# Attention in two parts around the experts, and the combining sum inside the second part

## The chip, the cores and the metric

The kernel runs on one core of a Trainium2 chip. The metric is the device time of one execution in microseconds; here it is the median of three runs. Names of engines in views: PE is TensorE (PEld its weight loads), DVE is VectorE, ACT is ScalarE, POOL is GpSimd, SP is SyncE, which here issues nearly all DMAs.

## What is computed

A layer norm feeds two branches, and both are added to the input. One is causal attention with 16 heads of 16 over 4 sequences of 2048 tokens of width 256, the other a mixture of 8 experts of which each token uses two.

```python
xn = _layernorm(x)
x = x + attn(xn, w_qkv, w_o) + ffn(xn, gate_w, gate_up_proj, down_proj)

# attn, per head
scores = q @ k.T / sqrt(d_model)           # causal
out = softmax(scores) @ v                  # then the heads side by side, @ w_o

# ffn
routing = softmax(hidden @ gate_w.T); topk_weights, topk_indices = top_k(routing, 2)
gate, up = split(hidden @ gate_up_proj[e]) # for each expert e
out = sum over e of routed[:, e] * ((silu(gate) * up) @ down_proj[e])
```

## The kernel before, in words

The program has four stages, each a block of instruction streams for the engines with a barrier of all engines at its end.

`layernorm_qkv` (to about 190 us) normalizes the tokens, makes queries, keys, values and router logits, and stores the first two in DRAM.

`attention` (to 1676 us) runs 16 groups: a group is one sequence and four of its heads. A group has 40 steps (`STEPS`), a step being one block of 512 query columns (a chunk, `c`) against one tile of 128 keys (`kt`). In each step PE makes four score tiles, ACT their exps (line 1311), POOL cuts the diagonal ones (the masks, line 1096), and two steps later (`LAG`) PE multiplies by the values (line 1394). Since the exps need each query's maximum, PE makes all scores a second time ahead of need, in 72 units, and DVE reduces them (line 1147); `timetable()` fixes at which step each unit, fold, shift and evacuation stands, and units of the next group begin at step 18 of a group. A fold goes through POOL, PE and ACT, and SP sends its result as a shift row into the query operand (line 901). After the last key tile of a chunk ACT copies it out (the evacuation, line 1282), and SP stores it and its row sums in DRAM (lines 914 and 916). PE, DVE and ACT work in program order, so an instruction that waits holds back all behind it on its engine.

Other work is laid into the steps. GpSimd and VectorE pick each token's experts and number slots in groups 0 to 2. From group 3 to 15 POOL sends every token's row, with its slot's address, to `slot_d`, sorted by expert (`place`, line 984; tiles of 128 tokens, five a group, two sends each), and splits the experts' weights into two float16 parts (`split_weights`, lines 1083 to 1087; 16 chunks in groups 3 to 14), which are stored over values that are no longer needed.

`experts` (to 2090 us) takes 72 tiles of 256 slots: PE transposes the rows (line 1667), makes gate and up (line 1679) and the down product (line 1692); ACT and DVE stand between; ACT copies y (line 1596), and POOL scatters it by token (line 1575) into `y_d`, one plane for each of a token's two experts. From tile 8 on, each tile also carries the output projection of 128 tokens of attention (line 1703), divided by its sums (lines 1621 and 1630) and added to x in `acc`, which stays in SBUF.

`combine` loads for 16 blocks of 512 tokens both planes of `y_d` (line 1757), adds each with its routing weight to `acc` on DVE (line 1768) and stores the block (line 1782).

## Time and profile before

| what | us |
|---|---|
| median of three runs (2164.47 to 2168.62) | 2166.88 |
| the profiled execution | 2164.65 |
| its span, first to last instruction | 2162.9 |
| first evacuation of group 0 | 252.49 |
| last evacuation of attention ends | 1676.20 |
| first instruction of Combine | 2090.00 |
| PE busy in the span | 1916.1 (89%) |
| DVE busy | 1629.3 (75%) |
| ACT busy | 1552.7 (72%) |

The shares are means over stages with different limits; what a change in one of them is worth is to be read from the windows of that stage. A line of the view of windows gives, for a stretch, the busy time of each engine with its number of instructions, then the granted clock of PE (1.00 is full), the share of time the DMA engines were busy, and GB/s. A line of the timeline gives start, length, engine, line, operation, output and inputs, and in brackets how long the engine had been idle and what released it; neighbours of one kind are merged (x8), and the length is then that of all of them.

### The profile page before, as it was taken

How to read it: one execution, taken by the hardware profiler on the slowest of the kernel's cores; microseconds unless marked ns; L12 is line 12 of the kernel's file. 1: busy time of each engine (PE TensorE's matmuls, PEld its weight loads, DVE VectorE, ACT ScalarE, POOL GpSimd, SP SyncE). 2: the span in 40 equal slices, each digit the busy share in tenths (PEclk: the TensorE clock that was granted, in tenths of full speed). 3: DMA queues.
4: the chain of work that ended last, by engine and by line, in shares of the span. 5: the costliest groups of instructions: out<-in, count | busy, mean ns of one | idle time of the engine just before them, and what ended most of it. 6: DMA issues, size and time to landing. Idle time of an engine off the chain costs nothing. (4 is left out here: it accounts for less than half of the span.)

```text
span 2162.9 us, 55759 instructions
## 1 busy us (share of the span) xinstructions
PE 1916.1 (89%) x20908; PEld 881.8 (41%) x20909; DVE 1629.3 (75%) x2034; ACT 1552.7 (72%) x3212; POOL 699.6 (32%) x1012
## 2 busy tenths in 40 slices
PE   5996799999999999999999999999999799999940
PEld 2553233333333333333333333333323688878840
DVE  6776998988898889988899889988882333333347
ACT  3663488888888888888888888888889454555520
POOL 4442212131333323343233343433333233333320
PEclk9997799999999999999999999999999899999975
DMA  4884434213132231422313223132110545555549
GB/s 160 254 251 124 101 124 146 82 23 63 37 77 43 67 73 36 85 45 65 72 37 80 46 69 83 34 80 50 58 46 24 174 125 172 156 169 157 173 137 355
DMA packets 153830, 224.50 MB, mean 104 GB/s; under 512 B 22017, under 2 KB 108302, under 8 KB 153616
## 3 DMA queue, kind: packets, MB, share of 16 engines
q1 hardware_dynamic: 126928, 160.57, 29.2%
q0 software_dynamic: 13056, 33.65, 4.4%
q10 hardware_dynamic: 13632, 27.34, 3.3%
q8 instruction: 145, 2.38, 0.5%
q14 instruction: 69, 0.57, 0.1%
HBM read 125.39 MB, written 97.66 MB: 103 GB/s over the span
## 5 line engine op out<-in xcount | busy, mean ns | idle before, releaser
L1311 ACT ACTIVATE prob<-pS 128x512 f32<-128x512 f32 (+3 forms) x2560 | 1204.6, 534 | 210.9 <-PE pS L1373 174.0
L1147 DVE TENSOR_REDUCE part_max<-pM 128x2 f32<-128x1024 f32 (+1 forms) x1024 | 1161.9, 1187 | 117.7 <-PE pM L1345 95.9
L1394 PE MATMUL pO<-prob,v_op 128*32 128x256 f32 (+1 forms) x9216 | 710.9, 380 | 26.8 <-ACT oT_sb L1282 26.5
L1373 PE MATMUL pS<-q_op,k_op 50*128 50x512 f16 (+3 forms) x2560 | 529.4, 355 | 40.1 <-ACT prob L1311 39.9
L1345 PE MATMUL pM<-k_op,q_op 48*128 48x512 f16 (+3 forms) x2560 | 486.3, 354 | 40.0 <-DVE part_max L1147 29.1
L1373 PEld LDWEIGHTS pS<-q_op,k_op 50*128 50x128 f16 x2560 | 149.3, 93 | 546.0 <-ACT prob L1311 466.5
L1096 POOL TENSOR_SCALAR_AFFINE_SELECT prob<-prob 128x512 f32<-128x512 f32 x256 | 163.9, 640 | 615.9 <-ACT prob L1311 606.7
L1394 PEld LDWEIGHTS pO<-prob,v_op 128*32 128x32 f32 x9216 | 183.5, 108 | 334.7 <-issue 172.4
L1679 PE MATMUL pGU<-xgT,v_low 128*128 128x256 f16 x1728 | 204.2, 276 | 12.9 <-ACT xgT L1590 12.0
L1679 PEld LDWEIGHTS pGU<-xgT,v_low 128*128 x1728 | 166.4, 99 | 53.1 <-issue 28.5
L1590 ACT ACTIVATE xgT<-pXT 128x1024 f16<-128x1024 f16 x72 | 73.7, 1024 | 139.6 <-PE pXT L1667 127.2
L1345 PEld LDWEIGHTS pM<-k_op,q_op 48*128 48x128 f16 x2560 | 131.2, 95 | 77.4 <-DVE part_max L1147 54.2
L984 POOL DMA_INDIRECT slot_d<-rows,slots x128 | 132.0, 1031 | 79.4 <-POOL rows L982 45.6
L1649 DVE TENSOR_TENSOR hid_parts<-hid,hid_parts 128x512 f16<-128x512 f32 x72 | 49.9, 693 | 142.2 <-ACT hid_parts L1609 142.2
L1150 DVE TENSOR_REDUCE part_max<-pM 128x4 f32<-128x512 f32 (+1 forms) x128 | 122.3, 956 | 33.6 <-PE pM L1351 31.4
L1351 PE MATMUL pM<-cover,pick 64*128 64x128 bf16 (+1 forms) x2048 | 128.2, 206 | 0.0
L1646 DVE SCALAR_TENSOR_TENSOR hid<-pGU,hid_scale,gate 128x512 f32<-128x512 f32 x72 | 54.0, 749 | 95.5 <-ACT gate L1603 60.0
L1351 PEld LDWEIGHTS pM<-cover,pick 64*128 64x128 bf16 x2048 | 102.0, 97 | 53.6 <-issue 3.0
L1575 POOL DMA_INDIRECT y_d<-y,rows x72 | 70.2, 975 | 146.2 <-ACT y L1596 132.8
L1692 PE MATMUL pY<-v_low,hid_parts 128*128 x864 | 106.7, 273 | 4.3 <-DVE hid_parts L1649 4.3
L1575 POOL DMA_INDIRECT y_d<-y,xg x72 | 70.2, 975 | 123.8 <-ACT y L1596 112.5
L966 POOL TENSOR_SCALAR shift_s<-shift 128x16 f32<-128x16 f32 x64 | 16.4, 257 | 259.3 <-issue 228.0
(167 smaller groups left out, 1393.6 us busy)
## 6 DMA issues: line engine op xcount, KB each, us to landing
slot_d<-clear ACTq DMA_DIRECT2D x36, 514.0 KB, 3.6
split_d<-parts SPq DMA_DIRECT2D x64, 256.0 KB, 2.6
rows<-xn_d SPq DMA_DIRECT2D x64, 256.0 KB
ys<-y_d SPq DMA_DIRECT2D x32, 512.0 KB, 10.9
q_op<-split_d SPq DMA_DIRECT2D x96, 128.0 KB, 4.4
k_op<-split_d SPq DMA_DIRECT2D x96, 128.0 KB, 7.6
rows<-slot_d SPq DMA_DIRECT2D x36, 257.0 KB
xg<-slot_d SPq DMA_DIRECT2D x36, 257.0 KB
```

Of the source, the lines that this page charges most:

```text
L984: nc.gpsimd.indirect_dma_start(slot_d, bass.IndirectOffsetOnAxis(slots[:, tile, rank:rank + 1].bitcast(U32), 0), rows.of[q][:, rank, :], None,
L1096: nc.gpsimd.affine_select(out=tri, in_=tri, compare_op=ALU.is_ge, fill=0.0, base=0, pattern=[[0, GH], [1, P]], channel_multiplier=-1).then ...
L1147: nc.vector.tensor_reduce(part_max[c % 2][:, :, pairs[0], qt % QT, slot], pM[bank][:, :, 0:w], AX.X, ALU.max).then_inc(bank_read[bank], 1)
L1150: nc.vector.tensor_reduce(part_max[c % 2][:, :, :, qt % QT, slot], pM[bank][:, :, 0:PAIRS * w].rearrange("p a (i k) -> p a i k", k=w), AX. ...
L1311: nc.scalar.activation(prob[s % RING][:, h, w0:CH], pS[score_bank(GH * s + h)][:, w0:CH], ACT.Exp, scale=kappa).then_inc(exp_done, 1)
L1345: last = nc.tensor.matmul(pM[bank][:, par, x * w:(x + 1) * w], q_op[v][rows, i, qt * P:(qt + 1) * P], k_op[v][rows, i, k0:k0 + w], start=T ...
L1351: last = nc.tensor.matmul(pM[bank][:, par, (x + 1) * w - P + half * HALF:(x + 1) * w], ops.pick[rows, half, :], ops.cover[rows, half, half ...
L1373: nc.tensor.matmul(pS[score_bank(GH * s + h)][:, w0:CH], k_op[u][rows, i, kt * P:(kt + 1) * P], q_op[u][rows, i, c * CH + w0:(c + 1) * CH] ...
L1394: last = nc.tensor.matmul(pO[h * VW:(h + 1) * VW, w0:w1], v_op[u][:, kt, h, :], prob[s % RING][:, h, w0:w1], start=kt == 0 and x == 0, sto ...
L1575: nc.gpsimd.indirect_dma_start(y_d, bass.IndirectOffsetOnAxis(xg[n % XG][:, h, D:D + 1].bitcast(U32), 0), y[n % YR][:, h, :], None, bounds ...
L1679: last = nc.tensor.matmul(pGU[u][:, side, f, :], ffn.part(e, c, w, side * FF + f * P, P), xgT[u][:, x, c, :], start=c == 0 and (w, x) == T ...
L1692: last = nc.tensor.matmul(pY[:, h, :], hid_parts[u][:, x, c, h * P:(h + 1) * P], ffn.part(e, c, w, 2 * FF, D), start=c == 0 and (w, x) == ...
```

## The change

Attention runs in two calls: groups 0 to 11 (the first three sequences), then `experts`, then groups 12 to 15. What was shared by the groups and must outlive the first call (maxima, shifts, semaphores) moves into `AttentionState`. Rows and weight chunks, which were spread over groups 3 to 15, are now sent in groups 3 to 11 (7 or 8 tiles and up to 3 chunks a group, at more steps).

A slot's row gets a column more: the token's routing weight, already times the scale of y. ACT copies y in two halves, each scaled by that column. `experts` projects 48 tiles of tokens instead of 64 and stores x plus projection in DRAM (`part_d`).

`combine` is gone. In groups 12 to 15 SP loads a block's partial rows and its two planes of y (four blocks a group), POOL adds the first plane and DVE the second, each in two halves of 128x512, and SP stores the block. The last four blocks take x instead of partial rows; they stay in SBUF, and the output of the last sequence is projected inside the last group, chunk by chunk: SP loads the stored attention rows and their sums back, DVE inverts and multiplies (`share`), PE projects, DVE adds (`add_rows`), SP stores. Of the last chunk, three quarters of the heads come from DRAM and the last quarter straight from SBUF, after the last evacuation. For that the value operand's padding columns are all one, so that the sums of a head stand in 16 rows.

```diff
-ROW = D + 1
+ROW = D + 2
...
+SPLIT_STEPS = [[13, 15], [17, 19], [27, 29]]
+CHUNK_STEPS = [LAG, LAG + 1, 20]
...
+HELD = GROUPS - HGS
+HELD_BLOCKS = HELD // HGS * T // BLK
...
+    ROW_TILES[ROWS_FROM + _t * (HELD - ROWS_FROM) * P // TOK].append(_t)
+SEND_STEPS = [(4, 6), (8, 10), (12, 14), (16, 18), (20, 22), (24, 26), (28, 30), (32, 34)]
+ROWS_STEPS = [1, 1, 1, 1, 12, 16, 20, 24]
...
+JOIN_STEPS = [4, 6, 12, 14, 16, 18, 24, 26]
+SECOND_STEPS = [6, 8, 14, 16, 18, 20, 26, 28]
+JOIN_LOADS = [36, 3, 8, 15]
+JOIN_STORES = [10, 18, 22, 30]
+JOIN_RING = JT
...
+BACK_STEPS = [16, 20, 30, 32]
+SHARE_STEPS = [24, 25, 34, 36]
+PROJECT_STEPS = [26, 29, 36]
+ADD_STEPS = [28, 30, 37]
+ROWS_OUT_STEPS = [30, 33, 39]
...
+CHUNKS_AT = {3: [0, 1], 4: [2], 5: [3, 4], 6: [5], 7: [6], 8: [7], 9: [8, 9], 10: [10, 11, 12], 11: [13, 14, 15]}
...
+                    nc.gpsimd.memset(v_op[:, :, :, HD:VW], 1.0)
...
+            def load_join(m):
+                q = m % JOIN_RING
+                if m >= JOIN_RING:
+                    sp.wait_ge(joined, 2 * (m - JOIN_RING + 1))
+                    sp.wait_ge(out_stored[q], 16 * (m // JOIN_RING))
+                sp.dma_start(join.base(m), join.part_t[m] if m < HELD_BLOCKS else join.x_t[m]).then_inc(join_loaded[q], 16)
+                for rank in range(2):
+                    sp.dma_start(join.ys[q][rank], join.y_t[rank, m]).then_inc(join_loaded[q], 16)
+
+            def store_join(m):
+                sp.wait_ge(joined, 2 * (m + 1))
+                sp.dma_start(join.out_t[m], join.base(m)).then_inc(out_stored[m % JOIN_RING], 16)
...
+            def load_share(c, heads, stored, back):
+
+                sp.wait_ge(o_stored[c % 2], STORES * stored)
+                n, cols = heads.stop - heads.start, slice(c * CH, (c + 1) * CH)
+                rows_of, half = slice(heads.start % HALF_HEADS * HD, heads.start % HALF_HEADS * HD + n * HD), heads.start // HALF_HEADS
+                sp.dma_start(join.o[c][rows_of, half, :], o_d[heads, :, bass.ds((BATCH - 1) * T + c * CH, CH)]).then_inc(back, 16)
+                sp.dma_start(join.sums[c][rows_of, half, :], sums_d[1][heads, cols].unsqueeze(1).to_broadcast([n, HD, CH])).then_inc(back, 16)
...
+            def store_rows(c):
+                sp.wait_ge(rows_out, 2 * (c + 1))
+                sp.dma_start(join.out_t[HELD_BLOCKS + c], join.base(HELD_BLOCKS + c)).then_inc(out_stored[c], 16)
...
+                sp.wait_ge(o_copied, NCH * GROUPS)
+                for x in range(GH):
+                    at = HALF + x * HD
+                    sp.dma_start(join.o[NCH - 1][at:at + HD, 1, :], oT_sb[1][x * VW:x * VW + HD, :]).then_inc(share_back[NCH], 16)
+                sp.wait_ge(rows_out, 2 * NCH - 1)
+                sp.dma_start(join.out_t[NBLK - 1][:, 0:JT // 2, :], join.base(NBLK - 1)[:, 0:JT // 2, :]).then_inc(out_stored[NCH - 1], 16)
...
+                    nc.gpsimd.tensor_copy(rows.of[q][:, :, D + 1:ROW], weights[:, :, tile:tile + 1]).then_inc(row_named, 1)
+                    wait_alone(pool, row_named, 2 * tile + 2, passed)
...
+            def join_blocks():
+
+                for m in range(NBLK):
+                    q, base = m % JOIN_RING, join.base(m)
+                    wait_alone(pool, join_loaded[q], 48 * (m // JOIN_RING + 1), passed)
+                    for half in range(2):
+                        cols = slice(half * JT // 2, (half + 1) * JT // 2)
+                        yield nc.gpsimd.tensor_tensor(base[:, cols, :], base[:, cols, :], join.ys[q][0][:, cols, :], ALU.add
+                                                      ).then_inc(summed, 1)
...
+            def join_second():
+
+                for m in range(NBLK):
+                    q, base = m % JOIN_RING, join.base(m)
+                    for half in range(2):
+                        cols = slice(half * JT // 2, (half + 1) * JT // 2)
+                        dve.wait_ge(summed, 2 * m + half + 1)
+                        yield V.tensor_tensor(base[:, cols, :], base[:, cols, :], join.ys[q][1][:, cols, :], ALU.add
+                                              ).then_inc(joined, 1)
...
+            def share(c, halves, back, count):
+
+                dve.wait_ge(back, count)
+                V.reciprocal(join.sums[c][:, halves, :], join.sums[c][:, halves, :]).then_inc(inverted, 1)
+                shares[0] += 1
+                dve.wait_ge(inverted, shares[0])
+                V.tensor_tensor(join.o[c][:, halves, :], join.o[c][:, halves, :], join.sums[c][:, halves, :], ALU.mult).then_inc(shared, 1)
+
+            def add_rows(c, half):
+
+                number, bank, turn = last_turn(2 * c + half)
+                m, cols = HELD_BLOCKS + c, slice(half * JT // 2, (half + 1) * JT // 2)
+                if half == 0:
+                    dve.wait_ge(joined, 2 * (m + 1))
+                dve.wait_ge(ring_written, number + 1)
+                V.tensor_tensor(join.base(m)[:, cols, :], pM[bank][:, :, 0:D], join.base(m)[:, cols, :], ALU.add).then_inc(bank_read[bank], 1)
+                dve.wait_ge(bank_read[bank], turn + 1)
+                dve.sem_inc(rows_out, 1)
...
+                act.wait_ge(o_copied, NCH * GROUPS)
+                for x in range(GH):
+                    at = HALF + x * HD
+                    act.dma_start(join.sums[NCH - 1][at:at + HD, 1, :], oT_sb[1][x * VW + HD:(x + 1) * VW, :]).then_inc(share_back[NCH], 16)
+                act.wait_ge(rows_out, 2 * NCH)
+                act.dma_start(join.out_t[NBLK - 1][:, JT // 2:JT, :], join.base(NBLK - 1)[:, JT // 2:JT, :]).then_inc(out_stored[NCH - 1], 16)
...
+            def project(c, half, halves, shares):
+
+                number, bank, turn = last_turn(2 * c + half)
+                if halves.start == 0:
+                    ring_free(bank, turn)
+                pe.wait_ge(shared, shares)
+                for i in range(PAR):
+                    q = PAR * half + i
+                    for x in range(halves.start, halves.stop):
+                        last = nc.tensor.matmul(pM[bank][:, i, 0:D], join.o[c][:, x, q * P:(q + 1) * P], w_o_sb[:, x, :],
+                                                start=x == 0, stop=x == KC - 1)
+                if halves.stop == KC:
+                    last.then_inc(ring_written, 1)
...
+                    if where == "last" and s in PROJECT_STEPS:
+                        c = PROJECT_STEPS.index(s)
+                        for half in range(2):
+                            project(c, half, slice(0, KC), c + 1)
...
+        def projecting(n):
+            return not isinstance(n, int) or GI <= n < PROJ_END
...
+            def store_part(m, q):
+                sp.wait_ge(proj_added, FREE + JT * (m + 1))
+                sp.dma_start(part_t[bass.ds(m, 1)].squeeze(0), part[q]).then_inc(part_stored[q], 16)
...
-                nc.scalar.activation(y[r % YR][:, :, :], pY[:, :, :], ACT.Copy, scale=ffn.y_scale[:, 0:1]).then_inc(y_copied, 1)
+                for h in range(HALVES):
+                    last = nc.scalar.activation(y[r % YR][:, h, :], pY[:, h, :], ACT.Copy, scale=xg[r][:, h, D + 1:ROW])
+                last.then_inc(y_copied, 1)
...
-def combine(nc, y_d, weights, acc, out):
...
+            attend(range(0, HELD), None)
+            experts(nc, rows, slot_d, tile_expert, ffn, y_d, ident_h, x, o_d, sums_d, inv_d, w_o_sb, part_d, clear, space)
+            join = Join(nc, throughout, low, v_all.high, part_d, y_d, x, out)
+            attend(range(HELD, GROUPS), join)
```

## Rows read from the trace of the kernel before

**Rows 1.** Windows: busy us and (instructions) of PE, PEld, DVE, ACT, POOL; clock, DMA, GB/s.

```profile
438.00:527.00 89.00, 83.95 (x1030) 28.29 (x1028) 80.28 (x77) 77.24 (x169) 19.01 (x39) 1.00 0.17 26
886.60:976.50 89.90, 84.57 (x1030) 28.53 (x1028) 80.85 (x77) 77.32 (x169) 35.87 (x56) 1.00 0.28 63
1710.00:2070.00 360.00, 349.96 (x3155) 300.34 (x3156) 136.56 (x256) 185.89 (x266) 128.69 (x132) 1.00 0.50 156
2090.00:2162.90 72.90, 0.00 (x0) 0.00 (x0) 53.22 (x128) 0.00 (x0) 0.00 (x0) 0.50 1.00 345
```

**Rows 2.** Chain of work that ended last: its last piece, start and length.

```profile
2158.96 0.40 DVE acc L1768
```

**Rows 3.** Timeline of Experts: reciprocal, down products, one projection and what follows it.

```profile
1688.79 6.55 DVE L1621 RECIPROCAL inv_sums<-sums 128x1024 f32<-128x1024 f32 x1 [53.91 <-DMA sums<-sums_d]
1695.26 0.65 DVE L1646 SCALAR_TENSOR_TENSOR hid<-pGU,hid_scale,gate 128x512 f32<-128x512 f32 x1
1703.51 1.47 PE L1692 MATMUL pY<-v_low,hid_parts 128*128 x12
1732.53 1.48 PE L1692 MATMUL pY<-v_low,hid_parts 128*128 x12
2068.84 1.03 PE L1703 MATMUL pP<-w_o_sb,oT 128*128 128x256 f32 x4
2069.71 2.78 PE L1679 MATMUL pGU<-xgT,v_low 128*128 128x256 f16 x24
2077.57 1.47 PE L1692 MATMUL pY<-v_low,hid_parts 128*128 x12
```

**Rows 4.** Groups by line and form: shape and count, busy us, mean ns, idle before.

```profile
L1596 ACT ACTIVATE y<-pY,y_scale 128x512 f32<-128x512 f32 x72 | 49.0, 680 | 2.7 <-PE pY L1692 2.7
L1603 ACT ACT_TABLE_LOAD x1 | 1.3, 1283 | 0.0
L1213 DVE TENSOR_TENSOR eq<-prb,best 128x512 f32<-128x512 f32 x2 | 1.4, 680 | 0.0
L1027 POOL TENSOR_TENSOR cand<-eq,e_less 128x512 f32<-128x512 f32 x2 | 2.5, 1272 | 0.0
L1096 POOL TENSOR_SCALAR_AFFINE_SELECT prob<-prob 128x512 f32<-128x512 f32 x256 | 163.9, 640 | 615.9 <-ACT prob L1311 606.7 <-PE pO L1394 7.8 <-POOL slots L1065 0.3
```

**Rows 5.** Timeline where groups 0 and 12 begin and where attention ends.

```profile
237.56 0.63 PE L1373 MATMUL pS<-q_op,k_op 50*128 50x512 f16 x2
252.49 0.63 ACT L1282 ACTIVATE oT_sb<-pO 128x512 f32<-128x512 f32 x1
1322.15 0.45 ACT L1311 ACTIVATE prob<-pS 128x128 f32<-128x128 f32 x2 [0.22 <-PE pS L1373]
1322.71 0.39 PE L1373 MATMUL pS<-q_op,k_op 50*128 50x512 f16 x2
1335.18 0.63 ACT L1282 ACTIVATE oT_sb<-pO 128x512 f32<-128x512 f32 x1
1671.66 2.59 ACT L1311 ACTIVATE prob<-pS 128x256 f32<-128x256 f32 x8
1675.60 0.60 ACT L1282 ACTIVATE oT_sb<-pO 128x512 f32<-128x512 f32 x1 [1.35 <-PE pO L1394]
1676.22 1.71 SPq L914 DMA_DIRECT2D o_d<-oT_sb  x4
```

**Rows 6.** Windows of group 0 and a later group, each of four evacuations.

```profile
252.49:343.95 91.46, 85.58 (x1030) 29.21 (x1028) 84.84 (x86) 77.92 (x171) 24.96 (x41) 1.00 0.41 134
1416.09:1505.81 89.72, 84.67 (x1032) 28.42 (x1028) 80.52 (x77) 77.55 (x169) 30.32 (x50) 1.00 0.25 59
```

**Rows 7.** Timeline of VectorE and GpSimd at the start of group 1.

```profile
337.73 0.68 DVE L1218 TENSOR_TENSOR hot<-e_less,first 128x512 f32<-128x512 f32 x1
337.78 1.13 POOL L1096 TENSOR_SCALAR_AFFINE_SELECT prob<-prob 128x512 f32<-128x512 f32 x1 [1.53 <-ACT prob L1311]
```

**Rows 8.** Timeline of the last chunk: a pair of score weight loads.

```profile
1655.26 0.18 PEld L1373 LDWEIGHTS pS<-q_op,k_op 50*128 50x128 f16 x2 [0.41 <-ACT prob L1311]
```

More of the change, by code:

```diff
@@ new lines, in attention, with sb, ps, sem @@
+def attention(nc, groups, state, join, ops, split_d, v_all, o_d, sums_d, slots, tokens, slot_d, clear, rows, xn_d, ends, tile_expert, space, weights, ident, w_largest, w_o, w_o_sb, gate_up, down, stage, ffn):
+    with ExitStack() as ctx:
+        stands = f"_{groups.start}"
+        def sb(name, shape, dt=F32):
+            return ctx.enter_context(nc.sbuf_tensor(name + stands, shape, dt))
+        def ps(name, shape, dt=F32):
+            return ctx.enter_context(nc.psum_tensor(name + stands, shape, dt))
+        def sem(name):
+            return ctx.enter_context(nc.semaphore(name + stands))
@@ L850, in attention, with last_turn @@
                                                                   for kind, rel, n in items(s, "inner"))
+        LAST_TURN = RING_FIRST + RING_PERIOD * (GROUPS - 1) + sum(kind in IN_RING for s in range(NSTEP) for kind, rel, n in items(s, "last")) + 1
+        def last_turn(x):
+            return turn_of(LAST_TURN + x)
         def units_at(s, place, where):
@@ L1720, in step @@
                     down_product(n - 1, 1 - u, expert_of(n - 1))
[L1721 removed]
+                if projecting(n):
                     project(r, k)
```

643 lines of the change are left out of this document (392 added, 251 removed).

## The prediction

> **What bounds the kernel now.** I read the view of engine time by stretches first [rows 1]. Attention fills the program: from 252.49 us, where the first output chunk is copied out, a group takes about 89.7 us, and TensorE, VectorE and ScalarE are all nearly full in it. Experts is bound by TensorE: 349.96 of 360 us. In the last 72.9 us, Combine, the DMA engines are busy all the time (share 1.00, 345 GB/s), TensorE and ScalarE do nothing, and the last sum ends at 2159.36 [rows 2], 3.5 us ahead of the end. So there are three stages with three different limits, and the one place where engines stand idle is Combine. The profiled execution took 2164.65 us for a span of 2162.9; the median of the three runs is 2.2 us above it.
>
> **Combine leaves the end.** Its whole stretch goes: -72.9 us. Its work comes back in the four closing groups and in a tail, both costed below.
>
> **Experts.** 16 of 64 projections leave it. The tiles run without projection at first: six of them between the down products at 1703.51 and 1732.53, so 4.84 us each; with it, 63 take until 2077.57, 5.48 us each [rows 3]. 16 x 0.64 = 10.2 us gained; the projection's own matmuls, 2068.84 to 2069.71, are 0.87 us per tile, so 13.9 is the other end. I take 10.2, since it is of whole tiles. The reciprocal of the sums shrinks from 1024 to 768 columns. It runs 6.55 us, and VectorE's first product waits for it till 1695.26: a quarter of it, 1.6 us, is gained. ScalarE's copy of y becomes two halves. A whole one is 0.68 us [rows 4], so the second costs 0 to 0.68 more per tile; ScalarE is busy 185.89 of 360 us, TensorE's next products hide it, and only the last tile shows it: +0.3 (without that cover 72 x 0.3 = 22). The stores of the partial rows stand on SP behind additions that are two tiles old, and row loads are still six tiles ahead. Together -11.5 us, between -16 and -10.
>
> **Stop and restart.** In the old kernel group 12's first scores start at 1322.71, while the last exps of group 11 end at 1322.60. At the old end of attention the last exp ended at 1674.25 and the evacuation at 1676.20: 1.95 us [rows 5]. Part one therefore ends at about 1324.55, 1.84 us later than group 12 now starts; the five small operations that number the tiles fall into the store and barrier that follow anyway. The restart is cold: with TensorE idle the granted clock is 0.50 in the last row of [rows 1], the lower of its two levels, 1.2 GHz. Group 0 started cold too: 14.93 us from first score (237.56) to first evacuation (252.49); warm group 12 needs 12.47 us for the same [rows 5]. That is +2.5 us, which contains the missing value steps of the previous group. The exp table comes back at 1.28 us [rows 4], ahead of the first exp: +1.3, or nothing if the first scores are later. Together +5.6, between +4 and +9 (a second cold stretch of the same price).
>
> **More GpSimd work in groups 3 to 11.** Seven or eight row tiles instead of five and up to three weight chunks instead of two, sent partly at steps that have masks. Every mask queued behind a row send is late, and TensorE's values wait for it. The trace varies this work: 19.01 us of GpSimd in the group from 438.00 (89.0 us long) and 35.87 in that from 886.60 (89.9 us) [rows 1]. By that slope some 12 us more cost 0.6 us in each of nine groups, 5 us; the values lag two steps behind, which hides most of it. I take +2, between 0 and +5. On SP, row loads and the third chunk now wait at steps 12 to 24 for rows that were sent eight steps before, so shift rows behind them shouldn't wait.
>
> **The sums in the closing groups.** Each of groups 12 to 15 gets 8 half sums of 128x512 on GpSimd and 8 on VectorE. The nearest rows are 1.27 and 0.68 us for such a shape [rows 4]. GpSimd loses its row sends and weight splits there, so it has room. VectorE has 89.72 - 80.52 = 9.2 us idle in a group [rows 6] against 8 x 0.68 = 5.4 us: it would fit if the idle time lay in the right places. Group 0 shows whether it does: nine more VectorE instructions than the later group (86 against 77), mostly of that shape, 84.84 us busy, and 91.46 us long instead of 89.72. So 1.74 us per group are passed on, when reductions of scores stand behind a sum and TensorE's unit waits for its bank. 4 x 1.74 = +7.0. Ends: 0 if the idle time takes all, 32 x 0.68 = +21.8 if it takes none. I take the row, as the same engine was loaded in the same steps.
>
> A sum on either engine takes both operands from SBUF, and the trace has one meeting of that kind: the mask at 337.78 took 1.13 us while VectorE ran a comparison of two SBUF tensors from 337.73 to 338.41 [rows 7]; masks take 0.64 us otherwise [rows 4]. The Trainium skill ("SBUF — State Buffer", Who interferes with whom) gives the reason: a VectorE instruction with two SBUF inputs and a GpSimd instruction that reads SBUF use one read interface, and whichever starts second is blocked until the first ends. That row agrees with it. The sum above takes no such waiting beyond what group 0 had; the third rival is what the rule makes of it.
>
> **The last group's projections.** Three of the last four blocks are projected in the last 14 steps: 16 matmul instructions each, four tiles' worth, 4 x 0.87 = 3.5 us. TensorE executes them in one piece, and exps are what bounds that stretch: TensorE's score loads wait 0.41 us for them twice in each step [rows 8]. So ScalarE starves for 3.5 us less the 0.9 us of scores it holds: 3 x 2.6 = 7.8, and the half projection ahead of the last values adds 1.7: +9.5. Ends: +3, if the waiting of three steps around each takes it up (0.8 x 3 each), and +13, with no scores held and the half block cold. VectorE is empty after step 18 of that group, and a share (a reciprocal like that of 6.55 us and a product of 1.4) is ready before its projection as I order them, with some 4 us to spare for the third.
>
> **The tail.** After the last evacuation: four DMAs issued in 1.71 us [rows 5] and about 2.6 to land (an estimate from the 3.5 us after the last addition, less issue and handover), together 4.4; half a reciprocal, 3.3, with its product, 0.7, and two handovers, 4.2 in all; eight projection matmuls, 1.74 us warm and, as TensorE has been idle, 3.3 cold; the last addition 0.7; and 3.5 from the last addition to the end, as now [rows 2]. Sum 16.1, between 12 (warm, quick landing) and 22 (landings twice as long).
>
> **How the numbers follow.** -72.9 - 11.5 + 5.6 + 2 + 7 + 9.5 + 16.1 = -44.2. Span 2162.9 - 44.2 = 2118.7; with the 1.75 around it 2120.4; as a median 2122.6. I say 2122. All good ends at once give -70, all bad ones -8.
>
> **Rivals.**
> First, the sums cost nothing: VectorE's 9.2 us idle take them, and the projections slip into the waiting time. -7 and -6.5: 2109. For it: idle time is larger than the work. Against it: group 0.
>
> Second, the loads delay the shift rows. SP sends the shift rows through the queue into which a block now puts 1.5 MB, 4.5 us at Combine's 345 GB/s [rows 1]. The fourth chunk's rows are sent four steps (9 us) before its scores. One block ahead of them is harmless, two are not. If each closing group loses one block's time, 4 x 4.5 = +18: 2140; with two, 2158. Against it: the DMA share in such a group was 0.25 [rows 6], and SP reaches that send with one block loaded at step 15.
>
> Third, it gets slower: the half sums hold each other up. Each of the 32 on VectorE would wait for a GpSimd sum (1.27) and then run 0.68, all of it on the path of the maxima: 32 x 1.95 = 62 instead of 7: 2177. That is the price by the rule named above, if every pair meets. It decides from (2166.9 - 2122.6 + 7) / 32 = 1.6 us per half sum. Against it: GpSimd runs its sums in bursts right after the masks of steps 3, 11 and 23, VectorE its own up to eight steps later; in 16 groups of masks one was caught.
>
> Fourth, it doesn't do what it says: the sums run late and the last rows go out one after another behind the last group, as Combine did. Twelve blocks at 4.5 us would then be +54, less the 7 of the sums: 2169, about no change. SP's stores in order speak against it.
>
> **Chances.** Forecast, 2108 to 2136: 0.58. First rival and better: 0.14. Second, up to 2160: 0.19. Third: 0.06. About no change: 0.03. A measurement here tells 0.2% (4.3 us) from no change; so faster 0.91, same 0.03, slower 0.06. The range of 8 in 10 reaches over the first rival and half of the second: 2099 to 2150.
>
> **What would show it.** Combine's stretch is gone, and the last two value steps of part one are followed by row loads; Experts is some 403 us from that point to the next first score; tiles without projection 4.84 us; closing groups 91.5 us between first evacuations, with VectorE near 85 us busy; sums at 0.68 and 1.27 us and no longer (a longer one is the lock); no wait of TensorE on shift rows; three gaps of some 2.6 us on ScalarE in the last chunk; 16 us behind the last evacuation. I would be wrong by most if closing groups took 95 us or more, or if the last group's TensorE waited for a share: both are chains over SP, DMA, VectorE and TensorE that the old kernel doesn't have.

## The result and the profile after

| | before | after |
|---|---|---|
| median, us (eight runs each) | 2167.75 | 2121.6 |
| ratio, 95% interval | | 0.979 (0.9777 to 0.9802) |
| profiled execution | 2164.65 | 2118.44 |
| its span | 2162.9 | 2116.7 |

The forecast was 2122. The span is 46.2 us shorter, where the sum of the terms said 44.2. Term by term, from the two profiles:

| term | forecast | measured |
|---|---|---|
| Combine leaves the end | -72.9 | -72.9 |
| Experts | -11.5 | -18.4 |
| stop and restart | +5.6 | +4.3 |
| GpSimd's work in groups 3 to 11 (and what moved in groups 0 to 2) | +2 | +2.7 |
| sums in the closing groups | +7 | +8.55 |
| last group's projections | +9.5 | +13.7 |
| tail | +16.1 | +15.8 |

The stop and restart count from the last exp of group 11 to the first evacuation of group 12, less Experts; the row below counts up to that exp. Two terms missed by 7 and by 4 us, in opposite directions; that the total fits owes something to that, which is luck.

The view of windows of the changed kernel, for two groups of part one, Experts, a closing group, the last chunk and the tail (columns as in [rows 1]):

```profile
886.96:977.42 90.46, 84.51 (x1030) 28.40 (x1028) 80.72 (x77) 77.42 (x170) 35.48 (x63) 1.00 0.31 71
1157.81:1247.92 90.11, 84.56 (x1030) 28.39 (x1028) 80.66 (x77) 77.47 (x169) 46.30 (x75) 1.00 0.33 78
1327.27:1722.71 395.44, 367.05 (x3360) 316.44 (x3361) 141.94 (x244) 216.65 (x361) 140.83 (x144) 0.98 0.53 158
1829.33:1921.04 91.71, 85.04 (x1030) 28.97 (x1028) 84.97 (x85) 77.64 (x169) 24.61 (x37) 1.00 0.43 116
2056.67:2100.30 43.63, 43.02 (x352) 20.56 (x350) 22.75 (x14) 27.01 (x58) 2.55 (x4) 0.93 0.27 83
2100.90:2116.70 15.80, 3.78 (x8) 2.53 (x8) 5.43 (x4) 0.00 (x1) 0.00 (x0) 0.68 0.17 50
```

The closing group looks as group 0 did in [rows 6]: 85 VectorE instructions, 84.97 us of them, 91.71 us long against 91.46. The last chunk took 29.92 us between its evacuations in the kernel before (1645.68 to 1675.60); now TensorE is busy all through it and ScalarE 27.01 of the 43.63 us.

The timeline of the changed kernel answers to [rows 5] (restart), to [rows 3] (reciprocal and first product of Experts, then a gap at 1503.73) and to [rows 2] (the end):

```profile
1340.31 4.95 DVE L1971 RECIPROCAL inv_sums<-sums 128x768 f32<-128x768 f32 x1 [11.89 <-DMA sums<-sums_d]
1345.18 0.65 DVE L1999 SCALAR_TENSOR_TENSOR hid<-pGU,hid_scale,gate 128x512 f32<-128x512 f32 x1
...
1503.73 1.03 PE L2056 MATMUL pP<-w_o_sb,oT 128*128 128x256 f32 x4
1508.54 4.35 PE L2032 MATMUL pGU<-xgT,v_low 128*128 128x256 f16 x24 [3.78 <-issue]
...
1722.71 0.61 PE L1666 MATMUL pS<-q_op,k_op 50*128 50x512 f16 x2 [8.78 <-PEq L1789]
1723.38 1.28 ACT L1597 ACT_TABLE_LOAD   x1 [8.56 <-PE pS L1666]
1737.62 0.63 ACT L1567 ACTIVATE oT_sb<-pO 128x512 f32<-128x512 f32 x1
...
2100.30 0.60 ACT L1567 ACTIVATE oT_sb<-pO 128x512 f32<-128x512 f32 x1 [3.03 <-PE pO L1687]
2105.17 3.35 DVE L1505 RECIPROCAL v_low<-v_low 128x512 f32<-128x512 f32 x1 [11.89 <-DMA v_low<-oT_sb]
2109.30 3.78 PE L1711 MATMUL pM<-w_o_sb,v_high 128*128 128x256 f32 x8 [9.07 <-DVE v_high L1508]
2113.12 0.69 DVE L1517 TENSOR_TENSOR last_rows<-pM,last_rows 128x512 f32<-128x512 f32 x1 [0.94 <-PE pM L1711]
```

From the first score of group 12 to its first evacuation are 14.91 us, as cold group 0 needed (14.93). The table load lies in that, and it isn't hidden: the first exp starts 1.96 us behind the first score (at 1724.67), where in group 0 it was 0.67 (238.23). Group 12 made that up later; its granted clock was 0.91 in the third 4 us behind the first score, that of group 0 0.74. The same stretch takes 14.84 to 17.94 us in the other profiles that restart. The tail goes nearly as forecast: loads landed after 4.2 us, half a reciprocal, a cold projection of 3.78 where 3.3 was said, and 2.9 us from the last addition to the end where 3.5 was said.

In the last chunk the same view gives TensorE's projections, and ScalarE's waits behind them:

```profile
2060.00 4.95 PE L1711 MATMUL pM<-w_o_sb,v_high 128*128 128x256 f32 x16
2070.97 3.72 PE L1711 MATMUL pM<-w_o_sb,v_high 128*128 128x256 f32 x16
2088.83 3.72 PE L1711 MATMUL pM<-w_o_sb,v_high 128*128 128x256 f32 x16
...
2065.38 6.12 ACT L1597 ACTIVATE prob<-pS 128x512 f32<-128x512 f32 x12 [5.20 <-PE pS L1666]
2075.12 14.24 ACT L1597 ACTIVATE prob<-pS 128x512 f32<-128x512 f32 x28 [3.61 <-PE pS L1666]
2092.92 3.14 ACT L1597 ACTIVATE prob<-pS 128x384 f32<-128x384 f32 x8 [3.56 <-PE pS L1666]
```

Three gaps, as said, but of 12.4 us together instead of 7.8. The first is the longest, and the windows of 4 us show why (the granted clock is the third column from the right):

```profile
2050.00:2054.00 4.00, 3.09 (x40) 0.95 (x32) 3.96 (x2) 2.73 (x9) 2.86 (x4) 1.00 0.08 24
2054.00:2058.00 4.00, 3.26 (x30) 0.98 (x22) 4.00 (x2) 4.00 (x9) 1.86 (x1) 0.71 0.00 0
2058.00:2062.00 4.00, 4.00 (x23) 1.95 (x16) 3.97 (x2) 1.36 (x3) 0.00 (x0) 0.50 0.15 35
2062.00:2066.00 4.00, 4.00 (x24) 2.58 (x22) 2.95 (x5) 0.62 (x2) 0.00 (x0) 0.93 0.00 0
```

TensorE was busy 3.09 and 3.26 of 4 us in the mask steps of the third chunk, the granted clock fell to 0.50 (1.2 GHz), and the first projection ran in that: 4.95 us instead of 3.72.

### The profile page after: what moved, and what is told of

The parts are those of the page before. It is cut to its first block and busy times, and to the rows that moved or that the text cites. A ratio compares the mean times of both kernels' runs of the same rounds, so it can differ in the third digit from the quotient of the medians.

```text
span 2116.7 us, 55243 instructions
## 1 busy us (share of the span) xinstructions
PE 1921.1 (91%) x20908; PEld 886.7 (42%) x20909; DVE 1619.9 (77%) x1924; ACT 1567.2 (74%) x3285; POOL 747.7 (35%) x1108
```

## The experiments

All differ from the changed kernel by the edit of which the main lines are shown. Ratios are to the kernel before, in runs on the same chip; the changed kernel's is 0.979. Stages come from the profiles and repeat far better than the whole: group 13 takes 91.69 to 91.72 us in the seven kernels that leave it alone, while Experts, unchanged, takes 395.4 to 400.9 us in nine profiles (mean 397.9; measured, as above, from the last evacuation of part one to the next first score).

| kernel | median, us | ratio (95%) | group 13 | last chunk |
|---|---|---|---|---|
| changed kernel | 2121.6 | 0.979 (0.9777 to 0.9802) | 91.71 | 43.63 |
| 1 VectorE's sums thin | 2116.5 | 0.9762 (0.9738 to 0.9786) | 89.34 | 43.59 |
| 2 GpSimd's sums thin | 2123.3 | 0.9795 (0.9773 to 0.9816) | 91.70 | 43.90 |
| 3 both on GpSimd | 2113.5 | 0.9766 (0.9747 to 0.9785) | 89.18 | 42.85 |
| 4 sums in light steps | 2138.2 | 0.9875 (0.9851 to 0.9899) | 95.13 | 42.89 |
| 5 sends off the masks | 2135.4 | 0.9852 (0.9836 to 0.9868) | 91.70 | 42.89 |
| 6 thin projections | 2120.7, one run | | 91.71 | 44.63 |
| 7 projections in quarters | 2124.2 | 0.9821 (0.9805 to 0.9837) | 91.72 | 45.34 |
| 8 Experts without its loop | 2117.4 | 0.978 (0.9764 to 0.9797) | 91.71 | 42.84 |
| 9 reciprocal later | 2124.9 | 0.9827 (0.9811 to 0.9844) | 91.71 | 43.85 |
| 10 projection in the tail | 2119.9 | 0.9791 (0.9772 to 0.981) | 91.69 | 37.50 |
| 11 combined | 2099.7 | 0.9693 (0.9676 to 0.9711) | 89.18 | 37.39 |
| 12 combined, early first projection | 2099.2 | 0.9682 (0.966 to 0.9704) | 89.19 | 33.55 |

### 1 to 3: whose sums cost the closing groups

```diff
-yield V.tensor_tensor(base[:, cols, :], base[:, cols, :], join.ys[q][1][:, cols, :], ALU.add
+yield V.tensor_tensor(base[:, cols, 0:1], base[:, cols, 0:1], join.ys[q][1][:, cols, 0:1], ALU.add
```

> All waits and increments stay, but each of VectorE's 32 half sums adds 2 columns instead of 512 (the second plane's addition is left out of the output). My theory: the 8.55 us by which the four closing groups are longer come from VectorE's half sums standing ahead of the maxima, so nearly all of it goes: closing groups about 2 us shorter each, the whole about 2113 us (ratio near 0.975). Rival 1: GpSimd's sums hold the masks back, VectorE's are hidden in its idle time: no change, 2121 us. Rival 2: the two engines' sums hold each other up at the shared read interface: the masks and GpSimd's sums get shorter, and about half of the 8.55 goes, 2117 us.

The second makes the same cut in GpSimd's sum:

```diff
-yield nc.gpsimd.tensor_tensor(base[:, cols, :], base[:, cols, :], join.ys[q][0][:, cols, :], ALU.add
+yield nc.gpsimd.tensor_tensor(base[:, cols, 0:1], base[:, cols, 0:1], join.ys[q][0][:, cols, 0:1], ALU.add
```

> The mirror of the run before: GpSimd's 32 half sums add 2 columns instead of 512 (the first plane's addition is left out of the output), VectorE's stay whole. My theory: GpSimd has room in the closing groups and costs nothing, so the time stays within 1.5 us of 2121.6. Rival 1 (masks held back by GpSimd): 2113 us. Rival 2 (mutual holding up at the read interface): VectorE's sums fall from at most 1.05 us to 0.68 each, the closing groups get about 1 us shorter each, 2117 us.

The third takes VectorE's sums away and lets GpSimd do them:

```diff
-SECOND_STEPS = [6, 8, 14, 16, 18, 20, 26, 28]
+SECOND_STEPS = [5, 7, 13, 15, 17, 19, 25, 27]
...
+                        wait_alone(pool, summed, 2 * m + half + 1, passed)
+                        yield nc.gpsimd.tensor_tensor(base[:, cols, :], base[:, cols, :], join.ys[q][1][:, cols, :], ALU.add
+                                              ).then_inc(joined, 1)
...
-                    if closing and s in SECOND_STEPS:
-                        next(joining)
```

> Both planes are added by GpSimd, one half sum at a time, the second one step behind the first and always at steps without masks; VectorE adds none. My theory (the cost is VectorE's): closing groups about 2 us shorter each, 2113 us, if GpSimd's 16 sums of 1.27 us a group still leave the masks on time. Rival: GpSimd becomes late, masks behind a sum hold up the value products: up to 8 x 1.27 = 10 us more a group, as much as 2160 us.

Group 13 in the windows of the three kernels, in this order:

```profile
1832.96:1922.30 89.34, 84.29 (x1030) 28.31 (x1028) 81.13 (x85) 77.41 (x170) 23.72 (x37) 1.00 0.44 121
```

```profile
1837.34:1929.04 91.70, 85.03 (x1030) 28.97 (x1028) 84.94 (x85) 77.65 (x170) 16.02 (x37) 1.00 0.42 116
```

```profile
1829.78:1918.96 89.18, 84.13 (x1030) 28.30 (x1028) 80.44 (x77) 77.41 (x170) 33.83 (x46) 1.00 0.44 120
```

With VectorE's sums thin a closing group is 2.1 to 2.4 us shorter; with GpSimd's thin it is the same to 0.01 us, though GpSimd has 8.6 us less to do; and with 16 whole sums on GpSimd it is 2.5 us shorter. So the cost is VectorE's alone, 2.5 / 8 = 0.32 us for a half sum of 0.68, and GpSimd had room for twice the work. The masks were not late. How the sums cost is in TensorE's waits for VectorE's reductions of scores, here from the first evacuation of group 12 to that of group 15, in the kernel before and the changed one:

```profile
PE pM L1345 <- DVE part_max L1147: 2.9, 6, 0.6
```

```profile
PE pM L1638 <- DVE part_max L1384: 6.7, 15, 0.6
```

In runs 1 and 3 they are 2.9 us in 6 waits again. As the whole times scatter by some 4 us, runs 1 and 3 show it there only weakly (their intervals touch that of the changed kernel); the groups show it plainly.

The durations of the sums in the changed kernel (by line; minimum, median, maximum in ns):

```profile
L1496 DVE TENSOR_TENSOR v_low<-v_low x24: 680/681/1049, 1740.8 to 1976.5; 128x512 f32<-128x512 f32 x24
L1296 POOL TENSOR_TENSOR last_rows<-last_rows,v_low x8: 1261/1267/2254, 2008.8 to 2053.6; 128x512 f32<-128x512 f32 x8
```

Of the 32 sums on VectorE four took 1.05 us instead of 0.68, one in each closing group, and of the 32 on GpSimd one took 2.25 instead of 1.27. None of them was held up by a sum of the other engine. The long one of group 13 starts in a mask:

```profile
1836.75 0.64 POOL L1328 TENSOR_SCALAR_AFFINE_SELECT prob<-prob 128x512 f32<-128x512 f32 x1 [7.86 <-ACT prob L1597]
1836.88 1.05 DVE L1496 TENSOR_TENSOR v_low<-v_low 128x512 f32<-128x512 f32 x1
```

GpSimd's long one, at 2053.6, starts in VectorE's product of a share (2053.42, 1.31 us). That agrees with the rule of the Trainium skill ("SBUF — State Buffer", Who interferes with whom) that a VectorE instruction with two inputs from SBUF and a GpSimd instruction that reads SBUF block each other: whichever starts second waits until the first ends. Run 2 leaves these meetings as they were (its four long sums take 1.05 us, again in masks), so its unchanged group says nothing of their price. They can explain little of the 2.1 us: they lengthen one sum a group by 0.37.

### 4: the sums in steps with few reductions

```diff
-JOIN_STEPS = [4, 6, 12, 14, 16, 18, 24, 26]
-SECOND_STEPS = [6, 8, 14, 16, 18, 20, 26, 28]
+JOIN_STEPS = [4, 6, 7, 12, 14, 16, 18, 24]
+SECOND_STEPS = [7, 11, 11, 22, 22, 23, 38, 39]
...
-JOIN_STORES = [10, 18, 22, 30]
+JOIN_STORES = [13, 24, 25, 39]
```

> VectorE's half sums move from steps 6, 8, 14, 16, 18, 20, 26, 28 of a closing group, most of which hold two reductions of scores, to steps 7, 11, 11, 22, 22, 23, 38, 39, which hold one or none; GpSimd's third sum moves to step 7, and the stores move behind them. My theory (a sum costs where reductions are dense, and nearly nothing in steps where VectorE idles): 4 to 7 us are gained, 2115 to 2118 us. Rival: VectorE's whole load in a group counts, wherever it stands: 2121 us. A second rival: the stores at step 39 hold back SP's loads and shift rows, and it gets slower, 2125 us or more.

It got slower by 16 us. My theory is refuted; the second rival had the number, but its reason is at most a part of it. Two windows of group 13:

```profile
1877.00:1885.00 8.00, 6.07 (x84) 2.41 (x83) 8.00 (x8) 5.96 (x15) 2.73 (x3) 1.00 0.39 132
1885.00:1893.00 8.00, 7.73 (x64) 2.15 (x60) 5.30 (x6) 4.83 (x9) 0.00 (x0) 0.57 0.09 19
```

The three sums of steps 22 and 23 stand together; VectorE is busy 8.00 of 8 us, TensorE waits and is busy 6.07; in the next window the granted clock is 0.57. Mask steps are short, and VectorE was not idle there just because few reductions stand there. Here a pair of sums did meet, too: VectorE's at 1880.45 takes 1.52 us, as GpSimd's runs from 1880.15 to 1881.42.

The edit did a second thing. GpSimd's third sum, moved from step 12 to 7, now waits for its block's load, and the masks behind it are late:

```profile
1846.47 1.26 POOL L1296 TENSOR_TENSOR v_low<-v_low 128x512 f32<-128x512 f32 x1 [9.86 <-DMA v_low<-y_d]
```

TensorE waits 1.78 us for such a mask (at 1848.38). In group 14, 100.86 us long, it waits 2.29 us at this place, and the granted clock is then 0.50 from 1944 to 1960 us. The stores, the second rival's reason, don't tell the groups apart: SP waits up to 16.4 us for VectorE's sum in group 13 as in group 14. What each of these parts costs, this run doesn't separate.

### 5: GpSimd's sends away from the masks

```diff
-SEND_STEPS = [(4, 6), (8, 10), (12, 14), (16, 18), (20, 22), (24, 26), (28, 30), (32, 34)]
+SEND_STEPS = [(4, 5), (6, 7), (12, 14), (16, 18), (24, 25), (26, 28), (30, 31), (32, 34)]
```

> In groups 3 to 11 the row sends of GpSimd leave the steps that have masks (8 to 11 and 20 to 23) and go to steps without (4 to 7, 12 to 18, 24 to 34). Groups 3 to 11 of the changed kernel are 4.05 us longer in sum than in the kernel before. My theory (masks stand behind sends): 2 to 4 us of that are gained, 2118 to 2120 us. Rival: the extra work is the third weight chunk and the rows' loads, or sends anywhere cost the same: within 1 us of 2121.6.

Groups 3 to 11 took 816.2 us instead of 801.1 from first evacuation to last. The waits between the first and the second evacuation of group 8, 22.70 us instead of 17.79 (engine, waiter and releaser, us in total, times, longest):

```profile
ACT prob L1597 <- PE pS L1666: 7.2, 8, 2.6
POOL rows L1197 <- DMA rows<-xn_d: 6.9, 1, 6.9
PE pO L1687 <- POOL prob L1328: 1.8, 1, 1.8
```

Sends pulled forward overtake the row loads: GpSimd stands 6.9 us for a DMA, its next masks are late, and TensorE waits 1.8 us for one; behind that the granted clock falls, to 0.76 in the mean of the stretch. So a mask behind a waiting GpSimd does cost. A send at a mask step, though, costs no more than elsewhere: in group 5, say, the stretch to the third evacuation, which lost its sends at masks, fell from 28.49 to 28.18 us, and the next one, which got them, rose from 35.72 to 36.27. What makes up the 4.05 us by which groups 3 to 11 got longer with the change stays open.

### 6 and 7: the last chunk

```diff
-                        last = nc.tensor.matmul(pM[bank][:, i, 0:D], join.o[c][:, x, q * P:(q + 1) * P], w_o_sb[:, x, :],
+                        n = D if c == NCH - 1 else 8
+                        last = nc.tensor.matmul(pM[bank][:, i, 0:n], join.o[c][:, x, q * P:(q + 1) * P], w_o_sb[:, x, 0:n],
```

> All waits stay, but the three projections inside the last chunk's steps multiply by 8 columns of the weights instead of 256 (248 of 256 columns of three of the last four blocks are left out of the output). The last chunk of the last group takes 43.63 us between evacuations now, 29.92 in the kernel before. My theory: the three blocks of TensorE work (3.72 us each) are what ScalarE starves for, so the chunk falls by 8 to 11 us, to 33 to 36 us, and the span to about 2107. Rival: the chain over SP, the loads, VectorE's reciprocals and TensorE's waits for a share sets it; then the chunk stays above 40 us.

```diff
-PROJECT_STEPS = [26, 29, 36]
+PROJECT_STEPS = [26, 30, 35]
...
+                    for c, at in enumerate(PROJECT_STEPS if where == "last" else []):
+                        if at <= s < at + JT:
+                            project(c, (s - at) // PAR, slice(0, KC), c + 1, range((s - at) % PAR, (s - at) % PAR + 1))
```

> The three projections of 16 matmul instructions are cut into quarters, one at the end of each of four steps (26 to 29, 30 to 33, 35 to 38), the additions go by halves, and the shares' loads, shares and row stores move by one to three steps to fit. My theory: a piece of 0.93 us is covered by the scores that ScalarE still holds and by TensorE's own waiting of 2 x 0.41 us a step, so the last chunk falls from 43.6 to 34 to 38 us and the whole gains 5 to 9 us: 2113 to 2117 us. Rival 1: TensorE has no slack even in pieces, the work of 11 us is paid in full wherever it stands: 2121 us. Rival 2: TensorE waits for a share or a bank more often, as VectorE's reciprocals are the chain: above 2122 us.

Run 6 fell to the rival by its number, 44.63 us, and yet not by its cause. Its windows, then its timeline:

```profile
2062.00:2066.00 4.00, 4.00 (x24) 3.08 (x24) 3.96 (x5) 0.48 (x1) 0.00 (x0) 0.50 0.00 0
2066.00:2070.00 4.00, 4.00 (x27) 0.72 (x22) 0.69 (x1) 2.77 (x6) 0.00 (x0) 0.50 0.52 155
2078.00:2082.00 4.00, 4.00 (x34) 0.83 (x30) 4.00 (x1) 2.76 (x6) 0.00 (x0) 0.54 0.29 103
...
2071.69 2.06 ACT L1597 ACTIVATE prob<-pS 128x512 f32<-128x512 f32 x4 [0.49 <-PE pS L1666]
2076.01 1.08 ACT L1597 ACTIVATE prob<-pS 128x512 f32<-128x512 f32 x2 [2.26 <-PE pS L1666]
2094.03 1.64 ACT L1597 ACTIVATE prob<-pS 128x384 f32<-128x384 f32 x4 [1.79 <-PE pS L1666]
```

ScalarE's gaps behind the second and third projection shrink to 2.26 and 1.79, with the blocks (2.15 and 1.95 us). But the granted clock, which fell at the same place, stayed between 0.50 and 0.82 from 2058 to 2082 us (0.73 in the mean of the chunk, 0.93 in the changed kernel), and at the lower level TensorE is behind in every step. With the columns taken away the clock did not come back as it had, so this run can't price them. Run 7 can, as its clock in the chunk is 0.93 too. ScalarE's waits for scores in the last chunk are

```profile
ACT prob L1597 <- PE pS L1666: 13.4, 5, 5.2
```

in the changed kernel, and in quarters

```profile
ACT prob L1596 <- PE pS L1665: 14.9, 13, 2.5
```

Twelve pieces of four instructions (1.13 us each, the first, at the lower clock, 2.08) cost 14.9 us in 13 waits, more than three blocks do. Rival 1 of run 7 holds: in these steps TensorE has no slack even for a quarter.

### 8 and 9: Experts

Run 8 writes the loop out, run 9 moves the reciprocal:

```diff
-            for n in range(2 * GI):
...
-            with eng.Fori(0, (PROJ_END // GI - 3) // 2) as i:
...
-            for n in range(PROJ_END - GI, SLOT_TILES):
+            for n in range(SLOT_TILES):
```

```diff
-            dve.wait_ge(sums_loaded, 16)
-            nc.vector.reciprocal(inv[:, :], sums[:, :]).then_inc(inv_done, 1)
...
                     add(r, k, turn, odd)
+                if below(n, 2) and n == 1:
+                    dve.wait_ge(sums_loaded, 16)
+                    nc.vector.reciprocal(inv[:, :], sums[:, :]).then_inc(inv_done, 1)
```

> Experts' 72 tiles are written out one after another; the loop of two iterations with 16 tiles each is gone. Between the two iterations the profile shows TensorE's products 3.8 us late without a releaser, and the two tiles there take 9.58 and 6.51 us against 5.37 for the others. My theory: that is the jump back of the loop, 5.3 us, and it goes: 2116 us. Rival 1: the stall is the load of new instructions at any place, and straight code pays it elsewhere: 2121 us. Rival 2: the stall is a late row load or a late scatter that happens to fall there: it stays at the same tile, 2121 us.

> VectorE's reciprocal of the sums (4.95 us) stands behind its work for the first two tiles of Experts instead of ahead of it. The first two tiles' gates lie 8.70 us apart, the next ones 3.80 and 4.44. My theory: the first product waits for the reciprocal only, so the first distance falls to about 5 us and 3 to 4 us are gained, as long as the first divided block is there by tile 8: 2118 us. Rival: the reciprocal's place only moves the wait, to the third tile or to the first projecting tile, whose operands are loaded 6 to 8 us later: 2121 us.

The gate is an activation on ScalarE, one per tile (line 1953 of the changed kernel). Distances between the gates of neighbouring tiles in us (from the timeline), summed:

| | first | next 7 | next 48 | of these, at the jump | last 15 |
|---|---|---|---|---|---|
| before | 10.08 | 34.40 | 265.2 | | 80.4 |
| changed kernel | 8.70 | 30.66 | 263.3 | 9.58, 6.51 | 68.1 |
| 8 without loop | 9.37 | 35.19 | 258.4 | 5.29, 5.24 | 67.5 |
| 9 reciprocal later | 5.64 | 39.12 | 263.1 | 10.01, 6.02 | 67.5 |
| 12 | 5.91 | 31.84 | 259.4 | 5.53, 5.25 | 67.9 |

Without the loop the gap of 3.78 us in which TensorE waits for nothing in the profile is gone, and the 48 tiles are 4.9 us shorter. (Behind the gap the granted clock was 0.50 from 1510 to 1512 us, and the 24 products took 4.35 us instead of 2.78 as in [rows 3].) The DMA view of 1500 to 1510 us of the changed kernel shows two packets in the queue that carries instructions, where the 10 us ahead and behind show one each (packets, MB, share):

```profile
q8 instruction: 2, 0.03, 1.7%
```

That agrees with the Trainium skill ("Runtime: NRT & Kernel Launch", Instruction fetch mechanics): a jump to code that isn't in the engine's buffer waits for a fetch. Run 8 shows that the gap is the loop's; that TensorE waited for that fetch is argued, not shown. The old loop, half as long a body, shows no distance over 5.94 at its jumps, so not every jump pays. In the whole time run 8 isn't told apart from the changed kernel; its first tiles were slower, by a cause that stays open (the seven distances sum up to 35.19, in the nine profiles with Experts unchanged to 30.7 to 34.1).

Run 9 gained 3.1 us at the first tile and lost 8.5 in the next seven, 5 against the slowest of those nine profiles. The waits of 1337 to 1386 us have a new line, TensorE's transposes for rows; the timelines of ScalarE and of SP's queue show two places to which the wait moved:

```profile
PE pXT L2021 <- DMA rows<-slot_d: 2.1, 1, 2.1
...
1352.62 0.63 ACT L1959 ACTIVATE hid_parts<-hid 128x512 f16<-128x512 f32 x1 [2.27 <-DVE hid L1997]
...
1352.04 0.34 SPq L1870 DMA_DIRECT2D inv_d<-inv_sums  x1
1366.84 5.73 SPq L1864 DMA_DIRECT2D rows<-slot_d  x4
```

ScalarE waits 2.27 us for the third tile's product, which stands behind the reciprocal. And SP waits for the reciprocal, with the loads of operands, of x and then of the next rows queued behind. The rival was right that the wait only moves, and to the third tile; its other place was not the first projecting tile, but the row loads. Why VectorE and ScalarE both stood still until 1361.2 (4.40 and 1.99 us, no releaser named in the profile) stays open.

### 10 to 12: where TensorE does idle, and all together

Run 10, with PROJECT_STEPS cut to [26, 29]:

```diff
+                for half in range(2):
+                    add_rows(NCH - 2, half)
                 share(NCH - 1, slice(1, KC), share_back[NCH], 32 + 32 * GH)
...
+                for c, halves, n in ((NCH - 2, slice(0, KC), NCH - 1), (NCH - 1, slice(0, 1), NCH), (NCH - 1, slice(1, KC), NCH + 1)):
+                    for half in range(2):
+                        project(c, half, halves, n)
```

> The third projection of the last group (16 matmul instructions, 3.7 us) and the first half of the fourth (8, 2.0 us cold) move from the last chunk's steps to behind the last values, where TensorE waits 8.4 us for the last loads and the reciprocal. The row store moves with them. My theory (a projection among the steps is paid in full, since TensorE has no slack there, and is free where TensorE idles): the last chunk falls from 43.6 to 37.5 to 39 us, the tail of 15.8 us stays or gets up to 1.8 us shorter, as the last eight instructions then find a TensorE that has just worked: span about 2110, 2114 to 2116 us. Rival 1: the additions of the third block delay the last reciprocal on VectorE, and the tail gets as much longer as the chunk shorter: 2121 us. Rival 2: the last chunk is set by the waits for shares, which stay: chunk above 42 us.

The end of its timeline:

```profile
2102.22 5.63 PE L1714 MATMUL pM<-w_o_sb,v_high 128*128 128x256 f32 x24
2111.68 3.78 PE L1714 MATMUL pM<-w_o_sb,v_high 128*128 128x256 f32 x8 [3.83 <-DVE v_high L1509]
```

The chunk falls by 6.1 us to 37.50, and the tail is 16.05: the 24 instructions are free behind the last values. The last eight are cold all the same, after 3.83 us of idling. In the whole time the gain doesn't show (0.9791). In the profiled execution other stages took it: group 0's first evacuation stands at 255.23 instead of 252.17, as the granted clock was 0.50 in 240 to 256 us instead of 0.79, and Experts took 3.0 us longer, 398.4, near the mean of 397.9 (the changed kernel's profile, with 395.4, was a short one). For the timed runs that is not shown.

Run 11 puts together runs 3, 8 and 10 and

```diff
+            sp.dma_start(sums[:, :], sums_d[0].rearrange("h (a t) -> (h a) t", a=P // HEADS)).then_inc(sums_loaded, 16)
             for r in range(rows.COUNT, XG):
                 load_rows(r, r)
-            sp.dma_start(sums[:, :], sums_d[0].rearrange("h (a t) -> (h a) t", a=P // HEADS)).then_inc(sums_loaded, 16)
```

Run 12 also has

```diff
-BACK_STEPS = [16, 20, 30, 32]
-SHARE_STEPS = [24, 25, 34, 36]
-PROJECT_STEPS = [26, 29, 36]
+BACK_STEPS = [8, 17, 28, 30]
+SHARE_STEPS = [19, 22, 31, 33]
+PROJECT_STEPS = [23, 28]
```

> Four edits together: both planes summed by GpSimd, the third projection and half of the fourth behind the last values, Experts written out without its loop, and the load of the sums ahead of four row loads at the start of Experts. By the runs so far and my theory of each: 6 to 9 us in the closing groups, 5 to 7 in the last chunk and tail, 5.5 at the loop's jump less 0 to 5 that the first tiles took longer, and 1.75 us of the first reciprocal: 2121.6 - 6 - 6 - 3 - 1.75, about 2105 us (2099 to 2110). Rival: the gains overlap, above all because VectorE's sums no longer fill the last group and the clock falls there: 2110 us or more.

> The combined kernel of the run before (2099.7 us, ratio 0.969) with the last group's first projection three steps earlier, at step 23 instead of 26: the loads of the first two shares move to steps 8 and 17, the shares to steps 19 and 22, the first addition and row store follow. In the run before, TensorE is busy only 6.5 of 8 us in steps 22 to 25, its granted clock falls to 0.61 for the 4 us behind, and ScalarE then waits 4.3 us for scores behind the first projection. My theory: a projection costs less where TensorE idles, and filling that place also keeps the clock: the last group falls by 2 to 4 us (last evacuation of the group from 79.25 to 75.5 to 77 us behind its first), the granted clock stays above 0.9 there, 2096 to 2098 us. Rival 1: TensorE idles there because scores wait for exps of short steps and for a shift row, a projection delays both, and it is paid in full: 2100 us, clock as before. Rival 2: the block delays the mask steps and the second share delays the additions: above 2102 us.

Run 11 takes 2099.7 us, 22 less than the changed kernel, and beats it and the kernel before by far more than the intervals. Its Experts took 387.9 us (run 12: 389.6), 8 to 10 less than the mean of 397.9: the jump and, by the first distance of 4.97 and 5.91, some 3 of the reciprocal's wait. Run 12 adds nothing that can be told: the last group from first to last evacuation is 79.05 instead of 79.25. The block moved from the fourth chunk to the third and took its price along; ScalarE's timeline and a window of run 12:

```profile
2042.59 4.09 ACT L1601 ACTIVATE prob<-pS 128x512 f32<-128x512 f32 x8 [4.30 <-PE pS L1670]
2058.21 19.34 ACT L1601 ACTIVATE prob<-pS 128x512 f32<-128x512 f32 x40 [3.62 <-PE pS L1670]
...
2048.00:2052.00 4.00, 4.00 (x30) 0.77 (x28) 0.00 (x0) 3.02 (x7) 0.00 (x0) 0.57 0.50 153
```

Filling the place did not keep the clock either. Rival 1 was right on both.

## Why the prediction came out, and where it failed

**Combine, tail: right.** -72.9, and 15.8 for 16.1, with two pieces of the tail half a microsecond off in opposite directions.

**Experts: the size was missed**, -18.4 for -11.5, beyond the good end of -16. The term "16 x 0.64" was off by 2 us: the last 15 distances fell from 80.4 to 68.1, 0.82 a tile. (The 4.84 us of a tile without projection, which I took for whole tiles, was a mixture: the same tiles run at 4.44 or at about 5.0 us, and a projecting tile at 5.24 when nothing else holds it.) The step that failed is that the sum put the other tiles at nothing. The first distance gave 1.4 (the reciprocal, 1.6 forecast), the next seven 3.7 that no term had (in another profile of the same code, run 2, only 0.3). The 48 behind them gave 1.9 although they hold the jump of the new loop, 5 us the other way; so some 6.8 us came from tiles that project in both kernels, by a cause that stays open. And one profile is a draw: by the mean of nine, Experts gained 15.9.

**Restart: right in size, in part by luck.** The cold 2.5 came as 2.44, with the table load in it. That load did hold the first exp back by its 1.28 us, as its term said; that the stretch was no longer than group 0's is due to what came later in it, not to the "or nothing" of the term.

**GpSimd in groups 3 to 11:** +4.05 instead of +2 (from the first evacuation of group 3 to the third of group 11), inside its bounds; groups 0 to 2 gained 1.28 that I didn't foresee. The slope it was read from doesn't hold in the changed kernel. GpSimd got 76 us more to do in the nine groups, 8.5 each and not 12, and of the two windows above the one with 46.30 us of it is the shorter. Run 5 doesn't bear out that the masks' delay behind sends is the cause.

**Sums: right in mechanism and nearly in size.** Group 0's 1.74 us per group was the price to take, and it was 2.1. Runs 1 to 3 show that it is VectorE's, and TensorE's waits for the reductions show that it comes about as forecast. The first rival (idle time takes them) falls with run 1; the third (the half sums hold each other up) with the changed kernel's own trace, where no sum was held up by a sum; the second (loads delay the shift rows) shows only in the last group, where a weight load for scores waited 0.85 us for a shift row (0.41 in the kernel before, 2.75 in run 1); the fourth didn't come.

**The last group's projections: too low**, 13.7 for 9.5, just beyond the bad end of 13. The step that failed is "3.5 us less the 0.9 us of scores it holds": ScalarE held nothing worth counting, each warm block of 3.72 us cost 3.6, and the first ran at half the clock and cost 5.2. The half block ahead of the last values cost the 1.7 us forecast (a wait of 3.03 instead of 1.35). That 0.8 us of waiting a step could take some of it up, my good end, is refuted by run 7.

One sum is wrong as it stands: all bad ends at once give -12, not -8. Nothing else hangs on it.

## What to carry to other kernels

In a pipeline of steps, idle time summed over a group is no room: price an added instruction by a stretch in which the same engine already carried such a load in such steps. Moving the sums to an engine that waits for others, here GpSimd, took their cost away (run 3); moving them to other steps of the same engine did not (run 4). Work for the engine that feeds the bottleneck was paid in full among the steps, whole or in pieces, and was free only where that engine waits for something long, as behind the last values. Before putting a wait elsewhere, read what stands behind it on its engine and in its queue: in run 9 a product and the row loads did, and waited 2.3 and 2.1 us where 3.1 had been gained.

## What was not expected of the hardware

The same tile of Experts runs at two paces, 4.44 and about 5.0 to 5.1 us, in one kernel and between runs of it; in the slower one ScalarE's copy of the transposed rows starts 1.18 to 1.30 us after TensorE's transposes do, in the faster one 0.65, behind the same TensorE work. Why was not found. The jump of a loop of 16 tiles cost 4.3 to 6.3 us in each profile, while a body of 8 tiles, in the one profile of the kernel before, cost at most 0.7. And the granted clock moves whole stages: after a cold start it rose at different times in different executions (3 us at group 0), it fell about the end of the third chunk of the last group in all fourteen profiles, the old kernel's too (0.69 in 4 us), in the changed kernel behind windows of 4 us in which TensorE was busy 3.09 and 3.26; and with fewer matmul columns behind that (run 6) it stayed low for most of 24 us.
